# A decoder of four layers: two sets of semaphores for alternate stages, one barrier each, and the decays of a selective scan kept in PSUM

## The diff under test

Each stage takes its semaphores from one of two pools of 32, in turn. The clears stay behind the block's barrier on GpSimd, and the barrier behind them is gone. In the scan stage the decays go to two PSUM banks (6 and 7) instead of three SBUF buffers, and the scan reads them there. The bank that held the output's product is given up: that product is now written over the bank of sums of its own sequence, once these have been read, and a later sequence's sums wait for that result to be added to X instead of for the sums to have been read. The first two decays wait until the last user of banks 6 and 7 has read them.

```diff
--- before.py
+++ after.py
@@ -222,12 +222,12 @@
 @contextmanager
 def phase(k):
 
-    s = Sems(k.pool)
+    k.phases += 1
+    s = Sems(k.pool[k.phases % 2])
     with k.nc.Block() as block:
         yield block, s
     for sem in s.names.values():
         k.nc.gpsimd.sem_clear(sem)
-    k.nc.all_engine_barrier()
 
 
 def weights(k, i):
@@ -1629,13 +1629,13 @@
     w, w_ready = weights(k, i)
     NS = 16
     ALLS = B * NS
-    BANK_B, BANK_C, BANK_Y, BANK_A, BANK_G, BANK_OUT = 0, 2, 4, 4, 6, 6
+    BANK_B, BANK_C, BANK_Y, BANK_D, BANK_A, BANK_G = 0, 2, 4, 6, 4, 6
     AFTER_Z, AFTER_OUT, AFTER_ADD = 4, 6, 9
     with ExitStack() as st, phase(k) as (block, s):
         sb = lambda n, *sh: st.enter_context(nc.sbuf_tensor(f"m_{n}", [128, *sh], F32))
         XC, CV, XS, Z = sb("xc", B, N + 2), sb("cv", 2, 2, N), sb("xs", B, N), sb("z", B, N)
         AB, RE, DT, DTX = sb("ab", B, N), sb("re", B, N), sb("dt", B, N), sb("dtx", B, N)
-        DA, BE, BX, H, HC = sb("da", 3, N), sb("be", 2, N), sb("bx", 2, N), sb("h", 2, N), sb("hc", 2, N)
+        BE, BX, H, HC = sb("be", 2, N), sb("bx", 2, N), sb("h", 2, N), sb("hc", 2, N)
         YZ = sb("yz", 2, N)
         REST = st.enter_context(nc.sbuf_tensor("m_rest", [32, 2, N], F32))
         MID = st.enter_context(nc.sbuf_tensor("m_mid", [32, 2, N], BF16))
@@ -1698,17 +1698,13 @@
                 if n == 0:
                     pe.wait_ge(s("re"), min(b + 3, B))
                     if b >= 2:
-                        pe.wait_ge(s("yz"), b - 1)
+                        pe.wait_ge(s("added"), b - 1)
                 pe.matmul(P[:, BANK_Y + b % 2, :], k.ident[:], HC[:, m % 2, :], start=n == 0, stop=n == NS - 1).then_inc(s("summed"), 1)
 
             def out(b):
                 pe.wait_ge(s("yz"), b + 1)
-                if b == 0:
-                    pe.wait_ge(s("rest"), B)
-                else:
-                    pe.wait_ge(s("added"), b)
                 for t in range(QT):
-                    last = pe.matmul(P[:, BANK_OUT, 128 * t:128 * (t + 1)], YZ[:, b % 2, 128 * t:128 * (t + 1)], w["wout"], start=True, stop=True)
+                    last = pe.matmul(P[:, BANK_Y + b % 2, 128 * t:128 * (t + 1)], YZ[:, b % 2, 128 * t:128 * (t + 1)], w["wout"], start=True, stop=True)
                 last.then_inc(s("out_full"), 1)
 
             conv_in(0)
@@ -1776,9 +1772,11 @@
             def decay(m):
                 if m % NS == 0:
                     a.wait_ge(s("dt"), m // NS + 1)
-                if m >= 3:
-                    a.wait_ge(s("scan"), m - 2)
-                a.activation(DA[:, m % 3, :], DT[:, m // NS, :], ACT.Exp, scale=w["a"][:, m % NS:m % NS + 1]).then_inc(s("da"), 1)
+                if m >= 2:
+                    a.wait_ge(s("scan"), m - 1)
+                else:
+                    a.wait_ge(s("rest"), B)
+                a.activation(P[:, BANK_D + m % 2, :], DT[:, m // NS, :], ACT.Exp, scale=w["a"][:, m % NS:m % NS + 1]).then_inc(s("da"), 1)
 
             conv_in(0)
             conv_in(1)
@@ -1865,7 +1863,7 @@
                 v.wait_ge(s("bx"), m + 1)
                 if m >= 2:
                     v.wait_ge(s("hc"), m - 1)
-                v.tensor_tensor_scan(H[:, m % 2, :], DA[:, m % 3, :], BX[:, m % 2, :], 0.0, ALU.mult, ALU.add).then_inc(s("scan"), 1)
+                v.tensor_tensor_scan(H[:, m % 2, :], P[:, BANK_D + m % 2, :], BX[:, m % 2, :], 0.0, ALU.mult, ALU.add).then_inc(s("scan"), 1)
 
             def out(m):
                 v.wait_ge(s("c_full"), m + 1)
@@ -1885,7 +1883,7 @@
                 v.wait_ge(s("out_full"), b + 1)
                 v.wait_ge(s("offset"), 1)
                 x = k.X[:, QT * b:QT * (b + 1), :].rearrange("p t d -> p (t d)")
-                v.tensor_tensor(x, x, P[:, BANK_OUT, :], ALU.add).then_inc(s("added"), 1)
+                v.tensor_tensor(x, x, P[:, BANK_Y + b % 2, :], ALU.add).then_inc(s("added"), 1)
 
             for b in range(B):
                 conv(b)
@@ -2277,7 +2275,7 @@
     k.identb = sb("identb", [128, 128], BF16)
     k.ones, k.warm = sb("ones", [128, 128]), sb("warm", [1, 1])
     k.P = nc.alloc_psum_tensor("P", [128, 8, 512], F32)
-    k.pool = [nc.alloc_semaphore(f"count{n}") for n in range(32)]
+    k.pool, k.phases = [[nc.alloc_semaphore(f"count{j}_{n}") for n in range(32)] for j in range(2)], 0
     k.w_loaded = [nc.alloc_semaphore(f"weights_{n}") for n in STAGES]
 
     k.stored = nc.alloc_semaphore("stored")
```

## The program it belongs to

```python
def _L1_attn_ref(u, Win, b_in, Wg, bg, Wout, bout, convw, convb, A, Wb, bb, Wc, bc, Wdt, bdt):
    ...
    def _selective_scan(x, A, Wb, bb, Wc, bc, Wdt, bdt):
        dt = jax.nn.softplus(x @ Wdt + bdt)
        Bm = x @ Wb + bb
        Cm = x @ Wc + bc
        dA = jnp.exp(dt[..., None] * A)
        dBx = dt[..., None] * Bm[:, :, None, :] * x[..., None]

        def step(h, ins):
            dA_t, dBx_t, C_t = ins
            h = dA_t * h + dBx_t
            y = jnp.einsum('bdn,bn->bd', h, C_t)
            return (h, y)
        ...
    x = u @ Win + b_in
    x = _depthwise_conv3_same(x, convw, convb)
    x = jax.nn.silu(x)
    x_ssm = _selective_scan(x, A, Wb, bb, Wc, bc, Wdt, bdt)
    z = jax.nn.silu(u @ Wg + bg)
    return x_ssm * z @ Wout + bout
...
x = _layernorm(x + _L1_attn_ref(x, ...), axis=-1)
```

## Baseline

| what | before |
|---|---|
| time, median of 3 runs (lowest to highest) | 2894.82 us (2891.86 to 2895.26) |
| time of the profiled execution | 2894.68 us |
| its span | 2893.0 us |
| granted TensorE clock, mean, as a share of full speed | 0.856 |
| busy over the whole span: TensorE, VectorE, ScalarE, GpSimd | 75%, 59%, 40%, 23% |
| busy from 489 to 647 us, the 64 scans: TensorE, VectorE, ScalarE, GpSimd | 108.2, 149.9, 80.1, 80.6 us of 158 |
| granted clock in the same stretch | 0.87 |

### Its profile

The page is one execution under the profiler, slowest core; times in us unless marked ns, Lnnn a source line. Parts: engine busy times, 40 slices in busy tenths (PEclk is TensorE's granted clock), DMA queues, the critical chain, the costliest instruction groups (busy, mean ns, idle before and its releaser), DMA issues. The chain is left out here.

```text
span 2893.0 us, 36794 instructions
## 1 busy us (share of the span) xinstructions
PE 2167.4 (75%) x11488; PEld 1283.5 (44%) x11488; DVE 1718.5 (59%) x4410; ACT 1162.0 (40%) x2237; POOL 664.8 (23%) x711
## 2 busy tenths in 40 slices
PE   6774795766737887798789989673778697678397
PEld 4562572224622222565445444461223365567254
DVE  3676437997947774544555554344776345456677
ACT  2442336543424554222676766331434322133122
POOL 0430003543420000000565556331222000153000
PEclk7786796897958999799999999785899798688699
DMA  1000000001022210000333222102220001000000
GB/s 34 34 1 6 0 0 5 0 0 48 1 56 55 42 32 0 1 0 25 97 79 83 73 76 54 45 1 46 48 52 7 1 0 61 25 1 1 0 1 14
DMA packets 37759, 79.99 MB, mean 28 GB/s; under 512 B 6912, under 2 KB 21248, under 8 KB 36448
## 3 DMA queue, kind: packets, MB, share of 16 engines
q1 hardware_dynamic: 37344, 77.36, 10.4%
q10 hardware_dynamic: 256, 0.68, 0.1%
HBM read 51.80 MB, written 7.34 MB: 20 GB/s over the span
## 5 line engine op out<-in xcount | busy, mean ns | idle before, releaser
L659 ACT ACTIVATE spt<-P 128x1024 f32<-128x1024 f32 (+3 forms) x256 | 220.9, 863 | 291.9 <-PE P L509 291.6
L2127 PE MATMUL P<-XT,W 128*128 x424 | 220.8, 617 | 63.1 <-ACTq L2161 63.1
L2203 DVE SCALAR_TENSOR_TENSOR X<-P,WE,X 128x128 f32 x576 | 162.3, 344 | 166.8 <-PE P L2144 162.2
L2144 PEld LDWEIGHTS P<-W,e_h 128*128 128x128 f32 (+1 forms) x1952 | 220.4, 191 | 61.3 <-issue 57.1
L2144 PE MATMUL P<-W,e_h 128*128 128x128 f32 (+1 forms) x1952 | 227.5, 278 | 3.4 <-DVE X L2203 3.4
L963 POOL TENSOR_TENSOR d_e<-d_e,d_rc 128x512 f32<-128x512 f32 (+3 forms) x256 | 179.6, 723 | 176.8 <-DVE d_rc L870 144.1
L524 PE MATMUL P<-spt,sva 128*32 128x512 f32 (+3 forms) x1024 | 213.5, 542 | 0.2 <-POOL spt L697 0.2
L2172 ACT ACTIVATE e_g<-P 128x512 f32<-128x512 f32 x148 | 88.4, 597 | 309.8 <-PE P L2127 309.8
L608 DVE TENSOR_REDUCE smf<-P 128x2 f32<-128x1024 f32 x128 | 153.0, 1221 | 77.1 <-PE P L497 75.1
L911 ACT ACTIVATE d_e<-d_e,d_mn 128x512 f32<-128x512 f32 (+3 forms) x256 | 141.7, 554 | 132.7 <-DVE d_mn L862 132.3
L2190 DVE TENSOR_TENSOR e_h<-e_g,P 128x512 f32<-128x512 f32 x148 | 101.7, 687 | 109.7 <-PE P L2130 107.4
(11 more groups left out here) (336 smaller groups left out, 4384.1 us busy)
## 6 DMA issues: line engine op xcount, KB each, us to landing
d_bt<-in_alibi SPq DMA_DIRECT2D x32, 512.0 KB, 3.7
d_moved<-d_raw SPq DMA_DIRECT2D x256, 64.0 KB, 2.4
ska<-parts_k SPq DMA_DIRECT2D x96, 64.0 KB
sqa<-parts_q SPq DMA_DIRECT2D x96, 64.0 KB
W<-in_w_L_xattn SPq DMA_DIRECT2D x1, 4291.0 KB, 13.7
W<-in_w_L_ffn SPq DMA_DIRECT2D x1, 3333.0 KB, 11.9
W<-in_w_L_ffn SPq DMA_DIRECT2D x1, 3155.0 KB, 10.5
parts_k<-sparts SPq DMA_DIRECT2D x8, 384.0 KB, 2.3
```

Source lines behind the costliest of these rows:

```text
L659: a.activation(PT[:, n % 2, :, t, N - late(t):N], P[:, BANK_T:BANK_T + 2, 0:late(t)], ACT.Exp, scale=SC).then_inc(s("exp"), 1)
L2127: pe.matmul(P[:, PG + j % 2, :], w["w1"][:, col:col + 128], x, start=True, stop=True).then_inc(s("gate"), 1)
L2144: last = pe.matmul(P[:, PY + j % 2, 128 * t:128 * (t + 1)], HT[rows, u % 2, blk, 128 * t:128 * (t + 1)], w2, start=n == 0, stop=n == len(p ...
L2203: last = v.scalar_tensor_tensor(x, y, k.WE[:, bass.ds(c * 4 + t, 1), e], x, ALU.mult, ALU.add)
```

## Forecast, written ahead of the run

Semaphore clears and second barriers between stages, and VectorE's scans in the scan stage, were taken to lie on the path that sets the end: 2894.8 - 39 - 28 = 2828 us, range 2812 to 2850 us.

## Timing with the edit

Change in run time: -2.3%.

| what | before | after |
|---|---|---|
| time, median (lowest to highest) | 2893.34 us (2884.72 to 2895.26), 4 runs | 2825.04 us (2821.74 to 2828.28), 4 runs |
| ratio, 95% interval | | 0.977 (0.9746 to 0.9793) |
| span of the profiled execution | 2893.0 us | 2826.5 us |
| granted TensorE clock, mean | 0.856 | 0.868 |

The account below looks back on a forecast made before the run.

Parts of the forecast that it names:

- the scan side: Scan stage, bound by VectorE: decays in PSUM leave one SBUF input, about 1.2 us a scan; 28 us taken as gain.
- The copy that the prediction names: Copy from SBUF to SBUF ahead of the scans: said to be stretched too, 1.24 us against 0.28 us.
- the product of 0.72 us: VectorE's product between scans, with one PSUM input: said not to be stretched while GpSimd works.
- the side of the boundaries: Between stages: 425 clears and second barriers over 39 boundaries cost 30 + 12 = 42 us; 39 us counted as gain.
- The 3 us that the prediction took off the 42: Stage starts: some begin with work waiting for GpSimd or a DMA, so 39 us counted instead of 42.
- The price of the other side: Scans slow from PSUM, exponential between them (51 us more), most boundary gain lost: about 2905 us; chance of slower 0.02.
- a ring of two decay buffers: Scan stage, in the unfavourable case: two-deep decay ring puts ScalarE's 0.71 us exponential between scans, some 64 x 0.8 = 51 us.
- TensorE kept up too: Scan stage: TensorE, busy for 108 of 158 us, was expected to follow at a step near 2.05 us.
- The step: Scan stage: a step near 2.05 us, which TensorE and ScalarE can both follow.

## Afterwards

### Why the prediction was right, and where its working was not

The prediction was 2828 us; measured were 2825.04 us, 68.3 us under the kernel before.

**The main cause on the scan side is GpSimd's multiplication beside the scan.** The prediction said that a scan of two SBUF inputs is held up while GpSimd works (1.72 us, against 1.23 us for the last one, which ran alone) and that a scan with its decays in PSUM would not be: 1.2 us each, 28 us in all. Measured were 1.22 us each and 29.6 us less from the first scan to the last. Shown by two runs: the old kernel with GpSimd's product cut to 8 of 512 columns had scans of 1.224 us out of SBUF, and the changed kernel with only the decays put back in SBUF had scans of 1.678 us and took 2857.9 us.

The old trace has the size of the hold as well. This is its timeline (start, duration):

```profile
540.76 1.27 POOL L1823 TENSOR_TENSOR m_bx<-m_be,m_dtx 128x512 f32<-128x512 f32 x1 [1.22 <-DVE m_h L1868]
...
541.78 1.33 DVE L1868 TENSOR_TENSOR_SCAN m_h<-m_da,m_bx 128x512 f32<-128x512 f32 x1
...
543.26 1.27 POOL L1823 TENSOR_TENSOR m_bx<-m_be,m_dtx 128x512 f32<-128x512 f32 x1 [1.23 <-DVE m_h L1868]
...
543.89 1.72 DVE L1868 TENSOR_TENSOR_SCAN m_h<-m_da,m_bx 128x512 f32<-128x512 f32 x1
```

GpSimd was at work until 544.53, 0.64 us into the scan at 543.89. The scan at 541.78 came later against its GpSimd operation, which ran from 540.76 to 542.03, 0.25 us into it. The overlap is 0.39 us longer, and the scan is 0.39 us longer (1.72 against 1.33): both scans end 1.08 us after GpSimd does, and so do all 62 scans of that trace that start under a GpSimd operation, within 0.02 us. Of the 1.22 us that a scan takes alone, 0.14 us pass while GpSimd still works, and the rest comes after it. In these 62 the scan is held until GpSimd is through and doesn't merely run at a lower rate: that would have put its end nearer to GpSimd's where the two overlap for longer, and it stays at 1.08 us. With one input in PSUM the operations of this stage show no such hold: a VectorE multiplication with one input in PSUM that started 0.42 us into a GpSimd operation took 0.68 us (the first line here), and 0.69 us with GpSimd quiet, at 650.33. The other order shows as well: a GpSimd multiplication that started at 491.42, 0.22 us into a scan, took 2.03 us instead of 1.27 (the second line).

```profile
541.18 0.68 DVE L1882 TENSOR_TENSOR m_yz<-P,m_z 128x512 f32<-128x512 f32 x1
...
491.42 2.03 POOL L1823 TENSOR_TENSOR m_bx<-m_be,m_dtx 128x512 f32<-128x512 f32 x1 [1.22 <-DVE m_h L1868]
```

The copy that the prediction names, from SBUF to SBUF, is in the old trace at both lengths, and so is an operation with one PSUM input (L1849) with GpSimd at work and idle:

```profile
476.93 1.33 POOL L1814 TENSOR_TENSOR m_dtx<-m_dt,m_xs 128x512 f32<-128x512 f32 x1
477.17 1.24 DVE L1860 COPY m_parts<-m_mid 32x512 bf16<-32x512 bf16 x1
...
479.13 0.75 DVE L1849 TENSOR_SCALAR m_re<-P,W 128x512 f32<-128x512 f32 x1
...
480.05 1.26 POOL L1812 TENSOR_TENSOR m_dt<-m_re,m_ab 128x512 f32<-128x512 f32 x1 [1.79 <-ACT m_ab L1768]
...
480.52 0.75 DVE L1849 TENSOR_SCALAR m_re<-P,W 128x512 f32<-128x512 f32 x1 [0.63 <-ACT m_ab L1764]
...
483.05 0.28 DVE L1860 COPY m_parts<-m_mid 32x512 bf16<-32x512 bf16 x1
```

The copy at 477.17 started 0.24 us into a GpSimd operation and ended 0.15 us after it, 1.24 us in all; the one at 483.05, with GpSimd idle, took 0.28 us. The operation out of PSUM took 0.75 us both at 479.13, with GpSimd idle, and at 480.52, 0.47 us into a GpSimd operation.

The prediction also took the product of 0.72 us as one that GpSimd does not stretch. The length is right, and it is 0.73 us where GpSimd's operation is cut to 8 columns. But it starts ahead of the GpSimd operation (543.04 against 543.26), so it says nothing of an instruction that comes second.

**The main cause on the side of the boundaries is the row of clears.** The prediction priced a boundary at 0.07 us a clear and 0.3 us for the second barrier, 30 + 12 = 42 us over 39 boundaries, and counted 39 us. The semaphores alone, changed in the kernel before, brought 40.6 us (by the ratio 38 us, its interval 33 to 43 us). Both prices were right: the old trace has 41.0 us between the block's barriers and the second ones, 30 us of clears and 0.28 us for each barrier, and clearing each semaphore twice cost 30.7 us, 0.072 us a clear.

A barrier added to the changed kernel ahead of the clears costs more, 0.35 us in the traces with one and with three of them. The old trace shows one thing that differs, though no run isolates it. It lists one drain of each engine at each barrier; at the second barrier behind the scan stage the drains of VectorE, ScalarE, TensorE and SyncE came at 653.3 us, as the row of clears began (653.2), and only GpSimd's came behind it, at 655.3:

```profile
L230 DVEq DRAIN  x1: 19/19/19, 653.3 to 653.3; - x1
...
L230 POOLq DRAIN  x1: 46/46/46, 655.3 to 655.3; - x1
```

**The 3 us that the prediction took off the 42 were for a loss that the traces don't bear out.** It expected some stages to lose part of the gain, since they begin with work that waits for GpSimd or a DMA. In the profiled execution with the semaphores alone, the boundaries gave 40.4 us (41.0 less the last clears), and the span fell by 46.8 us: all other work together was 6.4 us shorter, not longer. In that of the full change the parts outside the scans fell by 36.9 us, 3.5 us less than 40.4. One stage alone accounts for more than that, the self-attention in layer 1's feed-forward part, here before and after the change (stretch, length, busy time of TensorE, of its weight loads, of VectorE, ScalarE and GpSimd, then granted clock, DMA share and GB/s):

```profile
833.87:1153.51 319.64, 243.15 (x1312) 72.13 (x1312) 210.07 (x292) 145.32 (x154) 12.77 (x8) 0.91 0.20 42
```

```profile
783.08:1112.83 329.75, 242.78 (x1312) 72.16 (x1312) 211.31 (x292) 145.32 (x154) 12.43 (x8) 0.90 0.21 41
```

It is 10.1 us longer with its engines busy for as long, within 1.3 us. It took 319 to 321 us in five of the eight traces and 329 to 331 us in three. The change with one added barrier is among the short ones and the change with three among the long ones, so the change by itself doesn't decide it. The cause is open. With stages that vary by 10 us, it is partly luck that the prediction came within 3 us.

**The price of the other side didn't follow from its terms.** The prediction put slow scans with a decay between them (51 us more), and most of the boundaries' gain lost, at about 2905 us. Its own terms give 2894.8 + 51 - 39 = 2907 us with all of that gain kept, and more with most of it lost. Nothing in the outcome hangs on it.

**What the prediction feared didn't come.** It named a ring of two decay buffers that would put ScalarE's exponential between the scans. ScalarE does wait 42.3 us for scans now, but a decay is ready before its scan: it takes 0.69 us inside a step of 2.00 us, and VectorE waited for one only once, for 0.5 us. TensorE kept up too, busy for 94 of 127.7 us. The step was taken as 2.05 us and is 127.7 / 63 = 2.03 us.

### What to carry to other kernels

Where VectorE and GpSimd work side by side and VectorE sets the pace, look for the same instruction at two lengths: a long one that starts under a GpSimd operation (here 1.72 us) and a short one that does not (1.23 us). Here, putting one of the scan's two SBUF inputs in PSUM took it from 1.68 to 1.22 us on average; that takes banks, and a bank of sums that had been read took the output's product. Between stages, price a clear by the distance from one to the next (0.071 us here) and not by its listed length (0.044 us), and give neighbouring stages different semaphores, so that the clears run beside the next stage. A barrier was 0.35 us ahead of the clears and 0.28 us behind them, where the drains of four engines came as GpSimd began to clear; that this makes the difference was not isolated.

### What the runs showed that was not expected

The granted clock of TensorE in the scans' stretch went with the step and not with the change: 0.97 of full speed where steps were 2.03 us (the change, the change with a barrier, the old kernel with GpSimd quiet), 0.86 to 0.87 where they were 2.50 us (the kernel before, the semaphores alone, the decays back in SBUF). After the change it is 1.00 of full speed from 24 us into the scans to the end, the second line here:

```profile
481.00:500.00 19.00, 15.66 (x41) 5.57 (x40) 17.68 (x20) 12.66 (x20) 12.44 (x10) 0.91 0.00 0
500.00:603.90 103.90, 75.98 (x226) 27.93 (x225) 97.61 (x109) 64.44 (x99) 63.54 (x51) 1.00 0.00 1
```

Before the change, the stretch from 520 us on had 0.91 on average, 1.00 from 541 to 563 us and 0.50 from 527 to 529 us, for example:

```profile
520.00:646.00 126.00, 85.89 (x224) 31.80 (x222) 119.86 (x108) 63.55 (x98) 63.43 (x50) 0.91 0.00 1
```

TensorE was busy for 73% of the stretch after the change and for 68% of the one before. The higher clock is not where the gain came from: VectorE sets the step, and it stood idle ahead of its scans for 7.8 us after and 8.1 us before.

The hold by GpSimd also reaches an instruction that is tiny by itself. At the start of the scan stage of the kernel before, GpSimd adds a bias to the whole of X (2,048 columns), and an addition of 96 x 32 elements on VectorE takes until GpSimd is done:

```profile
452.11 0.17 DVE L1828 TENSOR_TENSOR m_pick<-identb 96x32 bf16<-96x32 bf16 x1 [1.48 <-PEq L230]
452.15 4.52 POOL L1807 TENSOR_TENSOR X<-X,W 128x2048 f32<-128x2048 f32 x1
452.31 4.40 DVE L1830 TENSOR_TENSOR m_pick<-m_pick,identb 96x32 bf16<-96x32 bf16 x1
```

The addition ahead of it, of the same size, took 0.17 us; this one ended at 456.71, GpSimd at 456.67.
